# A state-space decoder layer: both int8 quantisations of fronts 1 to 3 moved from VectorE to ScalarE, with a new order of the work

### What is the reference?

```python
def quant(x, scale):
    return jnp.clip(jnp.round(x / scale), -128.0, 127.0) * scale
...
x, z = jnp.split(jnp.einsum('bld,ed->bel', hidden_states, W_in), 2, axis=1)
x = quant(x, SCALE_X)                                    # 0.05
xc = depthwise_conv(x, conv_w)                           # 4 taps, causal
u = quant(silu(xc + conv_b[None, :, None]), SCALE_CONV_OUT)   # 0.05
dt, B, C = ...                                           # from u, softplus on dt
h = exp(dt * A) * h + (dt * u) * B                       # scan over time, 512 channels x 16 states
y = (einsum('bdn,bn->bd', h, C) + D * u) * silu(z)
```

### What was edited?

For fronts 1 to 3, ScalarE does the first quantisation in four passes instead of VectorE's clip and ScalarE's two passes: x/0.05 + M (M = 1.5 x 2^23, which rounds), then relu(M + 127 - that), then relu(255 - that), which is the clipped integer plus 128, then minus 128 into bf16. The second quantisation, whose input can't come near -128, is three passes: + M, relu(M + 127 - that), then 127 minus that. VectorE did it with one clip-and-add, and ScalarE took M off. Front 0 keeps VectorE's clips. All tables of beats are new; those of front 1 are shown in part.

```diff
-        magic = sb("magic", [P, 2])
+        magic = sb("magic", [P, 6])
...
+            def f_clip(b, i):
+
+                act.wait_ge(s["f_projx"], 2 * b + i + 1)
+                act.wait_ge(s["f_dt"], 2 * b)
+                go(xq[:, 2 * i:2 * i + 2, :], pair(front_bank(b, "x", i)), ACT.Identity, bias=magic[:, 0:1],
+                   scale=1.0 / QS).then_inc(s["f_clip"], 1)
...
             def f_xcopy(b, i):
                 act.wait_ge(s["f_clip"], 2 * b + i + 1)
                 act.wait_ge(s["pads_set"], 1)
                 o = xq[:, 2 * i:2 * i + 2, :]
-                go(o, o, ACT.Identity, bias=magic[:, 0:1], scale=1.0 / QS).then_inc(s["f_xcopy"], 1)
+                if b == 0:
+                    go(o, o, ACT.Identity, bias=magic[:, 0:1], scale=1.0 / QS).then_inc(s["f_xcopy"], 1)
+                    return
+                go(o, o, ACT.Relu, bias=magic[:, 2:3], scale=-1.0).then_inc(s["f_under"], 1)
+                act.wait_ge(s["f_under"], 2 * (b - 1) + i + 1)
+                go(o, o, ACT.Relu, bias=magic[:, 3:4], scale=-1.0).then_inc(s["f_xcopy"], 1)
...
+                back = magic[:, 4:5] if b else magic[:, 1:2]
                 go(q[:, 2 * i:2 * i + 2, TAPS - 1:TAPS - 1 + T], xq[:, 2 * i:2 * i + 2, :], ACT.Identity,
-                   bias=magic[:, 1:2]).then_inc(s["f_quant"], 1)
+                   bias=back).then_inc(s["f_quant"], 1)
...
+            def f_uclip(b, i):
+
+                act.wait_ge(s["f_silu"], 2 * b + i + 1)
+                o = v[:, 2 * i:2 * i + 2, :]
+                go(o, o, ACT.Identity, bias=magic[:, 0:1]).then_inc(s["f_uround"], 1)
+                act.wait_ge(s["f_uround"], 2 * (b - 1) + i + 1)
+                go(o, o, ACT.Relu, bias=magic[:, 2:3], scale=-1.0).then_inc(s["f_uclip"], 1)
...
-                go(u_t[b % 2][:, 2 * i:2 * i + 2, :], v[:, 2 * i:2 * i + 2, :], ACT.Identity,
-                   bias=magic[:, 1:2]).then_inc(s["f_u"], 1)
+                sign, back = (-1.0, magic[:, 5:6]) if b else (1.0, magic[:, 1:2])
+                go(u_t[b % 2][:, 2 * i:2 * i + 2, :], v[:, 2 * i:2 * i + 2, :], ACT.Identity, bias=back,
+                   scale=sign).then_inc(s["f_u"], 1)
...
+                for i, value in enumerate((MAGIC + 127.0, 255.0, -128.0, 127.0)):
+                    ve.memset(magic[:, 2 + i:3 + i], value)
...
 AT_F1 = {
...
-    "pe.f_conv": (228, 564), "pe.f_proj_z": (227, 228), "pe.f_xproj": (580, 580), "pe.f_cturn": (612,),
-    "pe.f_dtproj": (596, 620), "act.f_norm": (227,), "act.f_xn_copy": (229,), "act.f_xcopy": (512, 528),
-    "act.f_q": (512, 536), "act.f_tap": (521, 521, 537, 537), "act.f_vtanh": (536, 560), "act.f_u": (552, 572),
...
-    "dve.f_clip": (230, 520), "dve.f_conv": (536, 552), "dve.f_silu": (544, 568), "dve.f_uclip": (545, 568),
-    "dve.f_gate": (520, 544), "dve.f_dt": (644, 644), "dve.f_dtu": (644, 644),
+    "pe.f_conv": (604, 628), "pe.f_proj_z": (227, 620), "pe.f_xproj": (660, 660), "pe.f_cturn": (724,),
+    "pe.f_dtproj": (676, 692), "act.f_norm": (228,), "act.f_xn_copy": (229,), "act.f_xcopy": (528, 592),
+    "act.f_q": (544, 600), "act.f_tap": (576, 585, 608, 608), "act.f_vtanh": (624, 640), "act.f_u": (633, 648),
...
+    "act.f_clip": (504, 586), "dve.f_conv": (616, 637), "dve.f_silu": (624, 640), "act.f_uclip": (632, 648),
+    "dve.f_gate": (604, 636), "dve.f_dt": (716, 716), "dve.f_dtu": (716, 724),
```

More of the change, by code:

```diff
@@ L74 @@
 AT = {
-    "pe.rank_turn": (1,), "act.rank_copy": (6,), "act.split_wx": (0,), "act.split_wx_rest": (4,),
+    "pe.rank_turn": (372,), "act.rank_copy": (368,), "act.split_wx": (0,), "act.split_wx_rest": (3,),
     "dve.setup_wx_low": (3,), "dve.setup_weights": (0,), "dve.setup_masks": (2, 2, 2, 2), "pool.hadamard4": (0,),
-    "pe.hadamard_out": (3,), "act.hadamard_out": (568,), "dve.setup_conv": (0,), "dve.setup_wx": (1,),
+    "pe.hadamard_out": (3,), "act.hadamard_out": (288,), "dve.setup_conv": (0,), "dve.setup_wx": (1,),
 }
@@ L82 @@
     "pe.f_xproj": (482, 482), "pe.f_cturn": (483,), "pe.f_dtproj": (482, 482), "act.f_norm": (480,),
-    "act.f_xn_copy": (480,), "act.f_xcopy": (482, 482), "act.f_q": (482, 482), "act.f_tap": (483, 484, 484, 484),
-    "act.f_vtanh": (485, 486), "act.f_ztanh": (482, 482), "act.f_u": (486, 487), "act.f_split": (487,),
-    "act.f_ccopy": (488,), "act.f_abs": (487, 487), "act.f_exp": (487, 487), "act.f_softplus": (488,),
+    "act.f_xn_copy": (480,), "act.f_xcopy": (482, 482), "act.f_q": (482, 482), "act.f_tap": (483, 483, 483, 483),
+    "act.f_vtanh": (485, 486), "act.f_ztanh": (482, 482), "act.f_u": (486, 486), "act.f_split": (486,),
+    "act.f_ccopy": (487,), "act.f_abs": (486, 486), "act.f_exp": (486, 486), "act.f_softplus": (487,),
     "dve.f_clip": (481, 481), "dve.f_conv": (483, 485), "dve.f_silu": (484, 486), "dve.f_uclip": (485, 486),
@@ L91 @@
 AT_F2 = {
[L92 to L96, removed]
@@ L97 @@
-    "dve.f_silu": (496, 576), "sp.b_store": (696,), "pe.f_dtproj": (628, 716), "act.f_ztanh": (632, 656),
-    "dve.f_clip": (464, 476), "dve.f_dt": (740, 740), "pe.f_xproj": (612, 612), "act.f_norm": (432,),
-    "act.f_ccopy": (672,), "dve.f_conv": (488, 568), "dve.f_uclip": (568, 580),
+    "act.f_split": (624,), "act.f_softplus": (688,), "pe.f_proj_z": (637, 652), "act.f_xcopy": (528, 560),
+    "dve.f_dtu": (700, 748), "pe.f_turn": (484,), "act.f_exp": (680, 680), "act.f_vtanh": (568, 592),
@@ new lines @@
+    "act.f_abs": (664, 672), "pool.f_rstd": (476,), "act.f_tap": (544, 544, 568, 584), "pe.f_proj_x": (508, 524),
+    "act.f_xn_copy": (496,), "dve.f_gate": (644, 660), "pe.f_cturn": (788,), "pe.f_conv": (556, 580),
+    "act.f_u": (592, 608), "act.f_stats": (464,), "act.f_q": (536, 564), "sp.x_load": (480,),
+    "dve.f_silu": (576, 592), "sp.b_store": (696,), "pe.f_dtproj": (636, 668), "act.f_ztanh": (632, 656),
+    "act.f_clip": (520, 552), "dve.f_dt": (700, 700), "pe.f_xproj": (620, 620), "act.f_norm": (472,),
@@ L100 @@
+    "act.f_ccopy": (792,), "dve.f_conv": (568, 588), "act.f_uclip": (584, 600),
 }
 AT_F3 = {
[L103 to L110, removed]
+    "act.f_stats": (248,), "act.f_tap": (520, 520, 544, 544), "act.f_u": (608, 616), "pe.f_conv": (508, 596),
+    "dve.f_silu": (528, 609), "pe.f_proj_x": (468, 492), "act.f_ccopy": (736,), "act.f_clip": (472, 496),
@@ new lines @@
+    "act.f_exp": (697, 704), "act.f_softplus": (712,), "act.f_uclip": (600, 616), "pool.f_rstd": (268,),
+    "pe.f_turn": (460,), "act.f_abs": (696, 704), "act.f_xn_copy": (464,), "pe.f_proj_z": (604, 676),
+    "act.f_norm": (352,), "act.f_vtanh": (528, 609), "sp.b_store": (628,), "pe.f_dtproj": (652, 700),
+    "act.f_ztanh": (608, 680), "sp.x_load": (568,), "act.f_xcopy": (480, 504), "dve.f_dtu": (720, 720),
+    "pe.f_xproj": (636, 636), "act.f_q": (481, 536), "pe.f_cturn": (732,), "act.f_split": (656,),
@@ L111 @@
+    "dve.f_conv": (524, 600), "dve.f_gate": (608, 688), "dve.f_dt": (720, 720),
 }
 AT_R0 = {
[L114 to L126, removed]
+    "pool.ffn_pair": (476, 484, 500, 524, 524, 540, 548, 588, 588, 620, 620, 668), "pool.hot_e": (468,),
@@ new lines @@
+    "dve.p_mask": (689,), "pe.ffn_down": (661, 693, 724, 725), "dve.a_mask": (364,), "pe.o_turn": (301, 316),
+    "act.a_probs": (368,), "pe.a_scores": (348,), "pool.a_rstd": (364,), "pool.p_sum": (700,),
+    "pool.hot_diff": (460,), "pool.n_rstd": (388,), "dve.g_weights": (428,), "dve.g_hcopy": (448,),
+    "pe.ffn_base": (436, 436, 500, 516, 540, 564), "pe.g_lora": (428,),
+    "pe.ffn_lora": (461, 461, 477, 477, 500, 516, 532, 548, 556, 580, 580, 652), "pool.o_gate": (324, 332),
+    "act.ffn_act": (465, 465, 481, 512, 512, 529, 536, 552, 564, 592, 600, 658), "pe.o_proj": (332,),
@@ new lines @@
+    "pe.ffn_down_lora": (725,), "dve.a_x2": (372,), "pe.n_turn": (412,), "act.n_norm": (392,), "act.a_qk": (216,),
+    "pe.ffn_ranks": (605, 629, 684), "dve.g_hot": (428,), "sp.store": (784,), "dve.e_out": (728,), "pe.a_qk": (132,),
+    "sp.res_load": (296,), "dve.o_skip": (313, 324), "pe.g_logits": (413,), "act.n_copy": (409,),
+    "act.g_ecopy": (456,), "dve.g_select": (456,), "pe.g_turn_hot": (452,), "pe.g_turn_e": (452,),
+    "act.g_exp": (424,), "dve.o_x1": (344,), "act.a_stats": (352,), "dve.a_gate": (360,), "act.n_stats": (376,),
@@ L127 @@
+    "dve.g_top": (424,), "dve.ffn_gate": (464, 472, 493, 516, 520, 529, 536, 560, 561, 592, 600, 657),
 }
 AT_R2 = {
[L130 to L139, removed]
@@ L140 @@
-    "act.n_norm": (368,), "pe.n_turn": (372,), "dve.g_hcopy": (389,), "pool.hot_e": (495,), "dve.g_hot": (388,),
+    "pe.a_qk": (148,), "pe.o_proj": (324,), "pe.g_logits": (388,), "pe.g_lora": (390,), "pe.g_turn_hot": (389,),
+    "pe.g_turn_e": (420,), "pe.ffn_base": (390, 444, 468, 484, 501, 502),
+    "pe.ffn_lora": (396, 444, 444, 452, 468, 484, 484, 500, 501, 502, 502, 516), "pe.ffn_ranks": (548, 549, 550),
+    "pe.ffn_down": (548, 551, 552, 552), "pe.ffn_down_lora": (552,), "act.a_probs": (360,), "act.n_copy": (376,),
@@ new lines @@
```

(94 more changed lines are left out.)

### What does the profiler show before the change?

One profiled execution on the slowest core, in us unless ns is written; L12 is line 12 of the kernel. 1 busy time (PEld: TensorE's weight loads), 2 busy tenths in 40 slices (PEclk: granted clock), 3 DMA queues, 4 the chain that ended last, 5 costly groups with the idle time before them and its releaser, 6 DMA issues. The chain is left out here.

```text
span 398.5 us, 6717 instructions
## 1 busy us (share of the span) xinstructions
PE 332.7 (83%) x1850; PEld 263.6 (66%) x1850; DVE 340.9 (86%) x552; ACT 267.4 (67%) x718; POOL 278.6 (70%) x354
## 2 busy tenths in 40 slices
PE   6876868368576968789988979988899999999997
PEld 3655746256355747578866567776667788679996
DVE  6663899999999999999999999999989999755322
ACT  3757996879656686798956797587885675314330
POOL 1150966487676565779999574699999999835774
PEclk9889988659758999999999999999999999999999
DMA  7932101202000300110000210101110100000000
GB/s 266 385 143 81 27 28 39 68 28 54 27 26 2 106 28 29 26 28 27 28 29 0 77 32 28 53 26 30 53 29 0 53 2 1 2 0 28 1 3 26
DMA packets 12501, 19.13 MB, mean 48 GB/s; under 512 B 1072, under 2 KB 8688, under 8 KB 12208
## 3 DMA queue, kind: packets, MB, share of 16 engines
q1 hardware_dynamic: 12464, 18.71, 14.4%
HBM read 17.59 MB, written 1.11 MB: 47 GB/s over the span
## 5 line engine op out<-in xcount | busy, mean ns | idle before, releaser
L1264 POOL TENSOR_TENSOR bu<-b_rep,dtu 128x512 f32<-128x512 f32 x128 | 162.9, 1279 | 65.8 <-DVE h L1523 52.4
L1058 ACT ACTIVATE decay<-dt,small 128x255 f32<-128x255 f32 (+1 forms) x320 | 122.5, 424 | 52.0 <-DVE h L1523 51.3
L1523 DVE TENSOR_TENSOR_SCAN h<-decay,bu 128x512 f32<-128x512 f32 x128 | 154.6, 1211 | 2.0 <-POOL bu L1264 1.1
L660 PE MATMUL h_t<-small,h 128*128 128x128 f32 x512 | 83.0, 295 | 33.6 <-DVE acc L1534 30.0
L660 PEld LDWEIGHTS h_t<-small,h 128*128 128x128 f32 x512 | 63.1, 151 | 51.6 <-DVE h L1523 33.2
L1534 DVE SCALAR_TENSOR_TENSOR acc<-h_t,c_t,acc 128x512 f32<-128x512 f32 x120 | 87.7, 731 | 2.8 <-PE h_t L660 2.2
L1298 POOL TENSOR_TENSOR aw<-hg,h 128x256 f32<-128x256 f32 (+1 forms) x60 | 37.0, 619 | 7.8 <-DVE hg L1672 5.9
L776 PE MATMUL work<-xf_t,ffn 128*128 128x256 f32 (+1 forms) x192 | 40.1, 355 | 2.0 <-DVE hg L1672 1.8
L591 PE MATMUL work<-xn_t,w_in 128*128 128x256 f32 x128 | 32.4, 403 | 4.8 <-DVE dt L1504 2.5
L776 PEld LDWEIGHTS work<-xf_t,ffn 128*128 128x128 f32 x192 | 32.2, 190 | 6.0 <-issue 3.0
L591 PEld LDWEIGHTS work<-xn_t,w_in 128*128 128x128 f32 x128 | 24.8, 201 | 9.9 <-DVE dt L1504 2.9
(11 more groups left out here) (194 smaller groups left out, 538.5 us busy)
## 6 DMA issues: line engine op xcount, KB each, us to landing
b_rep<-b_rows SPq DMA_DIRECT2D x32, 256.0 KB, 3.2
ffn<-in_ffn SPq DMA_DIRECT2D x1, 3912.0 KB, 14.7
x_t<-in_x SPq DMA_DIRECT2D x4, 256.0 KB, 3.5
w_in<-in_w_in SPq DMA_DIRECT2D x1, 1024.0 KB, 6.3
x_res<-in_x SPq DMA_DIRECT2D x4, 256.0 KB, 2.8
out<-x SPq DMA_DIRECT2D x3, 256.0 KB, 4.0
h<-in_w_x SPq DMA_DIRECT2D x1, 544.0 KB, 7.1
aw<-in_w_out SPq DMA_DIRECT2D x1, 512.0 KB, 8.2
```

Of the source, the lines that this page charges most:

```text
L660: last = turn(h_t[k % 2][:, c * P:c * P + P], h[:, (4 * g + c) % HRING, m * P:m * P + P], ident[:, :])
L1058: last = go(bank[:, j, 1:], dt[b % 2][:, c, cols][:, 1:], ACT.Exp, scale=a_log[:, c, n + j:n + j + 1])
L1264: made = tt(into, blocks_of(b_rep[:, g % BRING, :], blocks), dtu[b % 2][:, c:c + 1, cols].to_broadcast([P, blocks, cols.stop - cols.start] ...
L1523: ve.tensor_tensor_scan(h[:, k % HRING, :], decay[k % 2][:, :], bu[:, k % 3, :], 0.0, ALU.mult, ALU.add).then_inc(s["scanned"], 1)
```

### What were the times without the change?

| | before |
|---|---|
| median of three, us | 400.0 |
| profiled execution, us (its span) | 400.26 (398.5) |
| VectorE (DVE) busy | 340.9 us, 86%, 552 instructions |
| TensorE (PE) busy | 332.7 us, 83% |
| GpSimd (POOL) busy | 278.6 us, 70% |
| ScalarE (ACT) busy | 267.4 us, 67%, 718 instructions |

### What did the forecast say?

VectorE was taken to bound the kernel where the change acts. From 400.0 us, 9 us of clips come off the path and 2 us of waits for late decays are added: 393.0 us, range 388.5 to 400.0.

### Faster or slower?

Run time went down by 1.2%.

The kernel after the change takes 395.96 us (median of four, 394.79 to 396.51) against 400.44 us before; the ratio is 0.9883, with a 95% interval of 0.984 to 0.9927. It is 4.5 us faster, where 7 were forecast.

The account below looks back on a forecast made before the run.

Parts of the forecast that it names:

- What bounds the kernel, VectorE: Where the change acts, VectorE bounds the kernel: busy 29.69 of 30 us between 160 and 190 us.
- what is freed before the last stretch: GpSimd fills its time from 280 us on; the last front's quantisations end by about 218 us, so savings shift that stretch whole.
- What leaves VectorE: Clips of x (677 ns) and u (898 ns) leave VectorE in six halves: 9.5 us, 9 of them on the path.
- That all of it stays gone: The clips removed from VectorE were counted as 9 us off the path, in the sum 400.0 - 9 + 2.
- That all three fronts pay: Clips removed in three fronts, two halves each; one of six pairs begins ahead of the steady stretch, so 9 us counted.
- What ScalarE gets: Per half, one pass reading the projection's bank (585 ns) and three more (707 ns each): 16.2 us, fitting ScalarE's idle time on average.
- What the waits cost: Two or three extra ScalarE passes before a decay make one scan wait a few tenths of a microsecond; 2 us for all.
- The new order, for which no time was counted: Front 1 leaves the head for the steady stretch, nearer to the end of batch 0; no time counted.
- The rival named as the strongest: ScalarE's order, not its average, decides: late decays or dt, 16 us exposed, 407 us; slower by over 1% had chance 0.11.

### Why was the prediction nearly right, and what it missed?

It forecast 393.0 us in a range of 388.5 to 400.0; measured are 395.96 us. The change made the kernel faster because 10.2 us of clips left VectorE, the engine that has no idle time in the scan stretch, and because the new order of the work left room for ScalarE's longer chain. It needs both. With the quantisations on ScalarE and every piece at the place that it had before (the old order), the kernel took 411.24 us against 400.52, 10.7 us slower. The new order with the clips on VectorE took 402.62 us, 2.2 us slower. Together they are 4.5 us faster. In the new order, moving the quantisations is worth 6.8 us (ratios to the kernel before of 1.0054 less 0.9883, of 400), and the traces of these two kernels, which differ in that alone, say the same: the last scan begins 6.8 us earlier.

- What bounds the kernel, VectorE: right. It is busy 30.00 of 30 us between 160 and 190 us after the change too. Right too is that what is freed before the last stretch, where GpSimd has the most work, shifts that stretch whole: between those two kernels the 79th scan begins 6.8 us earlier, and so does every one behind it.
- What leaves VectorE: 9.5 us were counted, of which 9 on the path; the groups show 10.2 gone. The mean of all eight clips behind the SiLU (898 ns) understated the six that went: the two that stay take 509 ns on average.
- That all of it stays gone: this is the term that was mis-sized. VectorE's busy time fell by 6.8 us, not by 9. The products dt*u grew from 5.1 to 7.2 us and a small cast from 0.5 to 1.6 us, since they now start inside a GpSimd product; an elementwise operation of 0.68 us takes 1.43 us there. For dt*u it is the new order (7.2 us with the clips on VectorE too, 5.1 in the old order); the cast fell into such a place in the old order as well. Putting two of the products back behind dt brought them down to 679 and 678 ns, but the kernel's time (397.37 us) couldn't be told from the changed kernel's.
- That all three fronts pay: not for front 1. Between the two kernels that differ only in the engine of the quantisations, fronts 2 and 3 bring 3.9 and 4.1 us, and front 1, beside the first scans, brings nothing net.
- What ScalarE gets: six times one pass from the bank and three more, 16.2 us, was near per pass (677 ns from the bank, where 585 was assumed, and 710 to 723 ns for the others, where 707 was).
- What the waits cost: 2 us were counted, for decays that come late behind passes in a row; VectorE's idle time grew by 2.7. The size was near by luck, since the cause was for the most part another. VectorE waited 2.5 us for decays in all, and of the two waits that make 2.0 of it only the shorter, 0.61 us, stands behind rectifying passes. The longer, 1.38 us at the third scan, stands behind a weight copy that the new order put among the first decays, and that was late because eight matmuls ran at a granted clock of 0.54 in that trace (3.65 us; 1.99 us at 1.00). Without the 18 rectifying passes the kernel takes 394.27 us, 1.7 us less by the ratios, which is within the scatter.
- The new order, for which no time was counted: here the reasoning missed most, though the number came out near, which is luck. By itself the order costs 2.2 us, and without it the move loses. The rival named as the strongest, that ScalarE's sequence and not its average decides, is what happens in the old order: the move made the kernel 10.7 us slower, where the rival reckoned with 7. There the 18 rectifying passes cost 7.3 us, and leaving front 1 on VectorE gave back 8.3 of the 10 us. In the trace of the old order the convolution waits for a bank that ScalarE reads out at 48.23 us and VectorE had at 44.30; TensorE idles 3.92 us and its 18 matmuls then take 4.00 us at a granted clock of 0.50 instead of 2.13 us at 1.00.

What stays open: in the old order the first rounding of front 1 stood at the first scan step, and not in the head, where VectorE's clip had been. An old order with a better place for it wasn't tried, so 10.7 us is the cost of this placement and not of every one. Nor was it tried which parts of the new order are needed; that front 1 has to run later (its dt at beat 716 and not 644, batch 1 beginning at 768) is the reading that fits the experiments, not one that was isolated. How much the rectifying passes cost in the new order lies inside the scatter of the runs. The gains of single fronts are read from one trace of each kernel.

### What carries over to other kernels?

Work moved off an engine without idle time is worth its duration only if every hand-over of the chain that it sits in stays in time: the receiving engine was idle for a quarter of the scan stretch before (busy 228 of 303 us from 42 to 345 us), and the move still lost 10.7 us until the pieces around it were put later. Look for single banks that the moved piece has to free, and for what stands behind them in each engine's program; when such a move disappoints, reorder before giving it up (here all that was gained in the end came from the two fronts well inside the scan stretch), and when a move and a new order come together, time each by itself, since here both were slower alone. Take durations for an elementwise operation from the instances that go, not from the mean of its group, when GpSimd runs beside it.

### What did the runs show of the hardware?

- Some VectorE operations with all their operands in SBUF wait for a GpSimd product inside which they start. The product dt*u takes 675 to 684 ns alone and 1.43 us when it begins 0.39 us after the start of a GpSimd product of 1.27 us. The addition that makes dt shows it within the kernel before: from 677 to 691 ns where one input is a bank of PSUM, from 1268 to 1558 ns in the three cases where both are in SBUF; the cases with a bank stay at 676 to 692 ns in every run. Not every operation on SBUF waits: two on 128x1 elements (into g_d) took 0.33 us together, beginning 0.21 us into a GpSimd product, and none of the eight in that trace took more than 215 ns. A cast of 128x16 elements took 1239 ns in one such place, against 172 to 175 ns in the others:

```profile
L1657 DVE CAST topf<-topi x5: 172/174/1239, 154.3 to 362.0; 128x16 f32<-128x16 uint32 x3, 128x8 f32<-128x8 uint32 x2
```

- The same 18 matmuls of the convolution took 2.13 us at a granted clock of 1.00 (2.4 GHz) and 4.00 us at 0.50 (1.2 GHz), there behind an idle time of 3.92 us. So a late hand-over to TensorE was paid twice there, in a stretch where the clock of all these kernels goes up and down (0.72 to 0.86 in the mean between 42 and 80 us).
- The idle time just before does not decide the clock alone. Eight matmuls of a projection stand behind the same 2.5 us of idle time in every trace: they took 1.99 us at 1.00 in the kernel before and in the one without rectifying passes, and 3.65 us at 0.54 in the changed one. In the changed kernel, where a copy of ScalarE waits for the matmuls behind them, a wait of VectorE for a decay followed, 1.38 us; in the one without rectifying passes, with the copy at the same place, none.
